# An eight-core bag-of-words network: tile 0's first piece of y inside tile 1's last chunk, and x prepared tile by tile

## The diff under test

VectorE prepares x for tile 0 alone, and for tile 1 after tile 0's second codes. Tile 0's highs of chunks 0 and 1 go ahead of tile 1's first counts, chunk 3's highs after its last ones; three dummy products instead of one stand ahead of them. ScalarE casts chunk 3 after tile 1's second sign, and VectorE takes the sign of group 10 instead of 9, after the lows of chunk 2. In the last two chunks tile 0's transposes and its first piece of y stand inside tile 1's first layer. b1 is added by ScalarE for half 0 and by VectorE for half 1. Tile 1's y has two pieces, not three.

```diff
@@ -53,11 +53,11 @@
     BUFS = 3
 
     CODED = [[(0, 3 * GR), (3 * GR, P)], [(0, 2 * GR), (2 * GR, P)]]
-    CUTS = [[0, 300, C], [0, 295, 460, C]]
+    CUTS = [[0, 300, C], [0, 340, C]]
     PIECES = [(t, cuts[i], cuts[i + 1]) for t, cuts in enumerate(CUTS) for i in range(len(cuts) - 1)]
 
 
-    SIGN_DVE = [2 * GROUPS - 3]
+    SIGN_DVE = [2 * GROUPS - 2]
     W_FIRST = 4
 
     ctx = ExitStack()
@@ -106,7 +106,7 @@
         high_copied = sem("high_copied")
         h_ready = sem("h_ready")
         ht_done = sem("ht_done")
-        ht_ready = sem("ht_ready")
+        ht_ready = [sem(f"ht_ready{c}") for c in range(DC)]
         y_done = sem("y_done")
         y_ready = sem("y_ready")
         stored = sem("stored")
@@ -198,20 +198,22 @@
 
             def add_b1(t):
                 act.wait_ge(b1_landed, 16)
-                for c in range(DC):
-                    act.wait_ge(ht_done, DC * t + c + 1)
-                    nc.scalar.activation(ht_sb[:, t, c, :], ht_bank(t, c), ACT.Identity,
-                                         bias=b1_sb[:, c:c + 1]).then_inc(ht_ready, 1)
+                act.wait_ge(ht_done, DC * t + 1)
+                nc.scalar.activation(ht_sb[:, t, 0, :], ht_bank(t, 0), ACT.Identity,
+                                     bias=b1_sb[:, 0:1]).then_inc(ht_ready[0], 1)
 
             split_high(0)
             split_high(1)
             for n in range(GROUPS):
                 sign(n)
             split_high(2)
-            for n in range(GROUPS, 2 * GROUPS):
+            sign(GROUPS)
+            sign(GROUPS + 1)
+            split_high(3)
+            for n in range(GROUPS + 2, 2 * GROUPS):
                 if n not in SIGN_DVE:
                     sign(n)
-            for c in range(3, NCH):
+            for c in range(4, NCH):
                 split_high(c)
             copy_high(0)
             add_b1(0)
@@ -227,33 +229,35 @@
                 ins.then_inc(prep, 1)
                 return steps[0]
 
-            def wrap_index():
-
-                x, w, y = x_sb[0:M, :], wrap[0:M, :], index[0:M, :]
+            def wrap_index(t):
+
+                rows = slice(t * P, (t + 1) * P)
+                x, w, y = x_sb[0:M, rows], wrap[0:M, rows], index[0:M, rows]
                 dve.wait_ge(prep, step(nc.vector.tensor_scalar(w, x, 0.0, float(vocab + 1), ALU.is_lt, ALU.mult)))
                 dve.wait_ge(prep, step(nc.vector.scalar_tensor_tensor(y, x, float(vocab), w, ALU.min, ALU.add)))
 
-            def make_places():
-
-                y, yy = index[0:M, :], wrap[0:M, :]
+            def make_places(t):
+
+                rows = slice(t * P, (t + 1) * P)
+                y, yy = index[0:M, rows], wrap[0:M, rows]
 
                 n = step(nc.vector.scalar_tensor_tensor(yy, y, LOW_BITS + LANE_BITS + 3, y,
                                                         ALU.logical_shift_left, ALU.bitwise_or))
-                lane = step(nc.vector.tensor_scalar(place[0:M, 0, :, 0], y, 32 - LOW_BITS - LANE_BITS,
+                lane = step(nc.vector.tensor_scalar(place[0:M, 0, rows, 0], y, 32 - LOW_BITS - LANE_BITS,
                                                     32 - LANE_BITS, ALU.logical_shift_left, ALU.logical_shift_right))
                 dve.wait_ge(prep, n)
 
-                low = step(nc.vector.tensor_scalar(place[0:M, LANE_PAIRS, :, 0], yy, LOW_BITS + LANE_BITS,
+                low = step(nc.vector.tensor_scalar(place[0:M, LANE_PAIRS, rows, 0], yy, LOW_BITS + LANE_BITS,
                                                    INT_SIGN | (64 * SLICE_PAIRS - 1),
                                                    ALU.arith_shift_right, ALU.bitwise_and))
                 dve.wait_ge(prep, lane)
-                pair = step(nc.vector.tensor_scalar(place[0:M, 0, :, 1], place[0:M, 0, :, 0], 32, None,
+                pair = step(nc.vector.tensor_scalar(place[0:M, 0, rows, 1], place[0:M, 0, rows, 0], 32, None,
                                                     ALU.bitwise_xor))
                 dve.wait_ge(prep, low)
-                step(nc.vector.tensor_scalar(place[0:M, LANE_PAIRS, :, 1], place[0:M, LANE_PAIRS, :, 0], 32, None,
+                step(nc.vector.tensor_scalar(place[0:M, LANE_PAIRS, rows, 1], place[0:M, LANE_PAIRS, rows, 0], 32, None,
                                              ALU.bitwise_xor))
                 dve.wait_ge(prep, pair)
-                n = step(nc.vector.tensor_scalar(place[0:M, 1, :, :], place[0:M, 0, :, :], 64, None,
+                n = step(nc.vector.tensor_scalar(place[0:M, 1, rows, :], place[0:M, 0, rows, :], 64, None,
                                                  ALU.bitwise_xor))
                 dve.wait_ge(prep, n)
 
@@ -300,6 +304,13 @@
                     nc.vector.tensor_tensor(half, h_ps[:, t, D + c * P:D + (c + 1) * P], half,
                                             ALU.add).then_inc(h_ready, 1)
 
+            def add_b1(t):
+
+                dve.wait_ge(b1_landed, 16)
+                dve.wait_ge(ht_done, DC * t + DC)
+                nc.vector.tensor_scalar(ht_sb[:, t, 1, :], ht_bank(t, 1), b1_sb[:, 1:2], None,
+                                        ALU.add).then_inc(ht_ready[1], 1)
+
             def add_b2(n):
                 t, first, last = PIECES[n]
                 dve.wait_ge(b2_landed, 16)
@@ -310,26 +321,33 @@
             nc.vector.memset(one[:, :], 1).then_inc(one_made, 1)
             dve.wait_ge(one_made, 1)
             dve.wait_ge(x_landed, 16)
-            wrap_index()
-            make_places()
+            wrap_index(0)
+            make_places(0)
             order = [(t, r0, r1) for t in range(TILES) for r0, r1 in CODED[t]]
             made = {}
             for n, group in enumerate(order):
 
                 if group not in made:
                     made[group] = make_planes(*group)
-                if 1 <= n < len(order) - 1:
+                if n == 2:
                     made[order[n + 1]] = make_planes(*order[n + 1])
                 make_codes(*group, made[group])
+                if n == 1:
+                    wrap_index(1)
+                    make_places(1)
             split_low(0)
             split_low(1)
+            split_low(2)
             for n in SIGN_DVE:
                 sign(n)
-            for c in range(2, NCH):
+            for c in range(3, NCH):
                 split_low(c)
             add_low(0)
+            add_b1(0)
+            add_b2(0)
             add_low(1)
-            for n in range(len(PIECES)):
+            add_b1(1)
+            for n in range(1, len(PIECES)):
                 add_b2(n)
 
         @block.tensor
@@ -379,63 +397,77 @@
                     nc.tensor.matmul(h_ps[:, t, D:2 * D], hits[:, t, k, :], w1_parts[:, k, 1, :],
                                      start=False, stop=False, skip_group_check=True)
 
-            def first_layer(t, c):
+            def first_layer(t, c, part=slice(None)):
                 pe.wait_ge(low_made, c + 1)
-                for k in range(CUT[c], CUT[c + 1]):
+                for k in range(CUT[c], CUT[c + 1])[part]:
                     last = nc.tensor.matmul(h_ps[:, t, :], hits[:, t, k, :],
                                             w1_parts[:, k, :, :].rearrange("p a d -> p (a d)"),
                                             start=(k == 0), stop=(k == KT - 1), skip_group_check=True)
-                if c == NCH - 1:
+                if k == KT - 1:
                     last.then_inc(first_done, 1)
 
-            def transposes(t):
+            def transpose(t, c):
+                pe.wait_ge(h_ready, DC * t + c + 1)
+                nc.tensor.transpose(ht_bank(t, c), h_sb[:, t, c * P:(c + 1) * P], ident[:, :]).then_inc(ht_done, 1)
+
+            def half_piece(n, c, a=0, b=None):
+
+                t, first, last = PIECES[n]
+                b = last - first if b is None else b
+                pe.wait_ge(w2_landed, 16)
+                pe.wait_ge(ht_ready[c], t + 1)
+                mm = nc.tensor.matmul(y_bank(n)[:, a:b], ht_sb[:, t, c, :], w2_sb[:, c, first + a:first + b],
+                                      start=(c == 0), stop=(c == DC - 1), skip_group_check=True)
+                if c == DC - 1 and b == last - first:
+                    mm.then_inc(y_done, 1)
+
+            def second_layer(n):
                 for c in range(DC):
-                    pe.wait_ge(h_ready, DC * t + c + 1)
-                    nc.tensor.transpose(ht_bank(t, c), h_sb[:, t, c * P:(c + 1) * P], ident[:, :]).then_inc(ht_done, 1)
-
-            def second_layer(n):
-                t, first, last = PIECES[n]
-                pe.wait_ge(w2_landed, 16)
-                pe.wait_ge(ht_ready, DC * (t + 1))
-                for c in range(DC):
-                    mm = nc.tensor.matmul(y_bank(n), ht_sb[:, t, c, :], w2_sb[:, c, first:last],
-                                          start=(c == 0), stop=(c == DC - 1))
-                mm.then_inc(y_done, 1)
+                    half_piece(n, c)
 
             pe.wait_ge(ident_made, 2)
```

(43 more changed lines are left out.)

## The computation

```python
B, M, N, D, C = (1024, 100, 5000, 256, 625)
bipr = jnp.zeros((b, n + 1), jnp.float32)          # b = x.shape[0], n = N
bipr = bipr.at[jnp.arange(b)[:, None], x].set(1.0) # x: [b, 100] indices
bipr = bipr[:, :-1]
h = bipr @ W1.T + b1                               # W1 [256, 5000]
return h @ W2.T + b2                               # W2 [625, 256]
```

## Where the time went without the edit

| | |
|---|---|
| time, median of 3 | 47.23 us (46.99 to 47.34) |
| profiled execution, own time | 47.12 us |
| its span, slowest core | 45.3 us (cores 44.7 to 45.3) |
| PE busy | 37.9 us (84%) |
| DVE busy | 28.3 us (62%) |
| ACT busy | 22.2 us (49%) |
| chain of waits, by engine | PE 59%, DVE 22%, DMA 5%, ACT 3% |

### Its profile

How to read it: one execution, slowest core, us unless ns; L and a number is a source line. 1 busy time by engine, 2 the same in 40 slices (tenths; PEclk the granted TensorE clock), 3 DMA queues, 4 the chain that set the end, 5 groups by cost and what they waited for, 6 DMA issues and landing times.

```text
span 45.3 us, 958 instructions; the slowest of 8 cores (44.7 to 45.3 us)
## 1 busy us (share of the span) xinstructions
PE 37.9 (84%) x392; PEld 31.2 (69%) x392; DVE 28.3 (62%) x66; ACT 22.2 (49%) x29; POOL 0.7 (2%) x6
## 2 busy tenths in 40 slices
PE   0699995699999999699999999999999999991000
PEld 0578883695959998488888888888867867790000
DVE  0029999999999969959999790982021044463000
ACT  3700503199999999999945809710035035000000
POOL 3200000000000000000000000000000000000000
PEclk9999999999999999999999999999999999999999
DMA  0289979710027899899999989840000000335300
GB/s 0 65 186 253 136 195 325 242 76 14 0 29 163 220 278 343 264 293 271 235 351 293 235 294 338 317 176 22 0 0 0 0 0 0 136 122 191 117 0 0
DMA packets 2978, 7.00 MB, mean 154 GB/s; under 512 B 442, under 2 KB 1182, under 8 KB 2974
## 3 DMA queue, kind: packets, MB, share of 16 engines
q1 hardware_dynamic: 2974, 6.95, 53.8%
HBM read 6.31 MB, written 0.64 MB: 153 GB/s over the span
## 4 chain that ended last, share of the span: by engine, by line
PE 59%; DVE 22%; DMA 5%; ACT 3%; issue 1%; DVEq 0%
PE h_ps L385 37%; DVE codes L277 12%; PE counts L401 8%; PE counts L358 7%; DMA x_sb<-x_t 5%; DVE planes L261 4%; ACT hits L192 3%; PE h_ps L372 3%; PE counts L394 2%; PE h_ps L401 1%; PE h_ps L379 1%; DVE index L234 1%; DVE wrap L240 1%; DVE place L256 1%; DVE y_sb L307 1%
## 5 line engine op out<-in xcount | busy, mean ns | idle before, releaser
L385 PE MATMUL h_ps<-w_parts,hits 128*128 128x512 f32 x72 | 17.1, 393 | 0.4 <-ACT hits L192 0.4
L385 PEld LDWEIGHTS h_ps<-w_parts,hits 128*128 128x128 f32 x72 | 13.4, 189 | 3.2 <-ACT hits L192 0.6
L186 ACT ACTIVATE w_parts<-w_raw 128x1024 fp32r<-128x1024 f32 (+1 forms) x11 | 10.5, 986 | 7.7 <-DMA w_raw<-w_lanes 7.7
L292 DVE TENSOR_TENSOR w_parts<-w_raw,w_parts 128x1024 fp32r<-128x1024 f32 (+1 forms) x11 | 12.0, 1126 | 2.3 <-ACT w_parts L186 2.3
L192 ACT ACTIVATE hits<-counts 128x960 fp32r<-128x960 f32 (+1 forms) x11 | 8.8, 893 | 1.1 <-PE counts L358 1.0
L358 PEld LDWEIGHTS counts<-codes 100*128 100x128 fp8e4 x256 | 6.8, 95 | 2.3 <-DVE codes L277 2.1
L340 PE MATMUL h_ps<-ident 128*128 128x256 f32 x22 | 7.0, 473 | 1.5 <-POOL ident L179 1.5
L358 PE MATMUL counts<-codes 100*128 100x40 fp8e4 x256 | 7.3, 179 | 1.2 <-DVE codes L277 0.9
L277 DVE TENSOR_SCALAR codes<-planes 100x288 int32<-100x288 int32 (+6 forms) x32 | 8.1, 336 | 0.0
L340 PEld LDWEIGHTS h_ps<-ident 128*128 128x128 f32 x22 | 5.0, 241 | 2.4 <-POOL ident L179 1.5
L300 DVE TENSOR_TENSOR h_sb<-h_ps,h_sb 128x128 f32<-128x128 f32 x4 | 1.0, 286 | 5.5 <-ACT h_sb L197 5.5
(11 more groups left out here) (23 smaller groups left out, 9.6 us busy)
## 6 DMA issues: line engine op xcount, KB each, us to landing
w_raw<-w_lanes SPq DMA_DIRECT2D x9, 512.0 KB, 7.8
w_sb<-w_t SPq DMA_DIRECT2D x1, 625.0 KB, 10.8
w_raw<-w_lanes SPq DMA_DIRECT2D x2, 256.0 KB, 4.7
b_sb<-b SPq DMA_DIRECT2D x1, 312.5 KB, 10.7
y<-y_sb SPq DMA_DIRECT2D x2, 82.5 KB, 3.3
y<-y_sb SPq DMA_DIRECT2D x1, 162.5 KB, 2.2
y<-y_sb SPq DMA_DIRECT2D x1, 150.0 KB, 2.3
y<-y_sb SPq DMA_DIRECT2D x1, 147.5 KB, 2.7
```

What stands on the lines that cost most here:

```text
L186: nc.scalar.activation(high_of(c), landed_of(c), ACT.Copy).then_inc(high_made, 1)
L292: nc.vector.tensor_tensor(low_of(c), landed_of(c), high_of(c).bitcast(fp32), ALU.subtract).then_inc(low_made, 1)
L385: last = nc.tensor.matmul(h_ps[:, t, :], hits[:, t, k, :], w1_parts[:, k, :, :].rearrange("p a d -> p (a d)"), start=(k == 0), stop=(k == ...
```

## Measured

Run time went up by 0.56%.

| | before | after |
|---|---|---|
| time, median of 16 runs each | 47.31 us (46.99 to 47.63) | 47.60 us (47.25 to 47.87) |
| ratio | | 1.0056 (95%: 1.0032 to 1.0079) |
| profiled execution, own time | 47.12 us | 47.70 us |
| its span, slowest core | 45.3 us | 45.9 us |
| last VectorE addition ends, mean of 8 cores | 41.40 us | 42.53 us |

The change makes the kernel 0.26 us slower. The last two lines are read from each core's timeline (the end of the last addition of b2, and the core's span less that). They show more than the total does: the arithmetic ends 1.13 us later on the average core, and the stores after it take 0.88 us less.

A forecast was written before the change was run, and what follows sets the result against it. TensorE, busy almost without a break from 13 to 41 us, was taken to set the end, with VectorE's codes feeding it before 16 us. Terms 0.5 - 0.4 + 0.2 + 0.25 + 0.15, taken as 0.6, gave 47.8 us, range 46.9 to 48.4.

The forecast's parts named there:

- the forecast's sum of 0.7 us: Whole kernel: 0.5 - 0.4 + 0.2 + 0.25 + 0.15, about 0.7 us slower, taken as 0.6 for overlapping waits.
- Half-width operations cost two thirds of full ones: VectorE's preparation of x: 128 elements about 0.14 us against 0.21 for 256; about 1.6 us twice, 0.8 us more.
- About 0.5 us of that delay reaches TensorE: Tile 1's second codes come 0.8 us later; TensorE had taken them up 0.28 us after they were ready.
- the early codes of tile 0 buy little: Tile 0's codes come 0.8 us earlier, but its six ScalarE signs still end near 13 us; dummy products fill that time.
- The 0.36 us gap at tile 1's last signs goes: TensorE after tile 1's counts: chunk 3's highs and three chunks of lows now cover the 0.36 us wait.
- the last count waits 0.2 us: Chunk 3's cast of about 1 us among ScalarE's signs delays group 8's sign, so TensorE's last count waits about 0.2 us.
- chunk 3 in halves costs 0.25 us: Tile 0's chunk 3 on TensorE as two 256-column halves: 1.16 us where 0.91 sufficed, 0.25 us more.
- The front's four terms: TensorE before the end part: codes' delay 0.5, covered gap -0.4, last count's wait 0.2, chunk 3's halves 0.25 us.
- At the end nothing is gained by moving tile 0's first piece: Last chunks: TensorE already runs through tile 0's first piece without a gap, so moving it gains no time there.
- The last addition grows by 0.15 us: Kernel's end: last addition grows from 165 to 285 columns, about 0.15 us; last store grows, one store fewer goes out.

The follow-up runs named there:

- the whole end part alone: Kernel before plus tile 0's first piece inside tile 1's last chunk, b1 added by two engines, tile 1's y in two pieces: 46.53 us, ratio 0.9952.

## Looking back

### Why the prediction was right in its direction and twice too large

The prediction was 47.8 us, 0.6 us more than before, with "slower by over 1%" as the likeliest outcome (0.46); the change costs 0.26 us (ratio 1.0056, 1.0032 to 1.0079), which is within 1%. **The main cause of the slower time is the front: tile 1's first counts start at 14.1 to 14.5 us instead of 13.0 to 13.2 on every core, and that part of the change alone costs 0.68 us (ratio 1.0146, 1.0083 to 1.0208). The cut of tile 1's y into two pieces instead of three, alone worth 0.45 us (ratio 0.9904, 0.9866 to 0.9941), gives a good part of it back.** The front is the preparation of x tile by tile with the new order of TensorE's and ScalarE's work up to the last chunks; the runs of single parts were each compared with the kernel before on one chip, apart from the two whole kernels. Against the forecast's sum of 0.7 us, the front cost 0.13 us more, the new order at the end about 0.23 us more, and the cut 0.60 us less: that the time came within 0.3 us of the forecast owes something to misses of opposite sign.

- *Half-width operations cost two thirds of full ones, so that preparing x in two goes costs 0.8 us more and brings tile 1's codes later.* Right, and a little low. The operations took 0.13 us over 128 elements and 0.21 over 256, and the last codes ended at about 16.4 us instead of 15.35, a delay of 1.0 us. "VectorE: DVE Perf Modes" of the Trainium skill, in its section on the TRN2 errata, says that such operations carry a fixed extra cost each, whatever their width; the trace agrees, as the time does not halve with the width (0.35, 0.21 and 0.13 us for 512, 256 and 128 elements).
- *About 0.5 us of that delay reaches TensorE, and the early codes of tile 0 buy little, since its signs still end near 13 us.* As a size it fits, as a cause it is half the truth. The signs had ended at 13.8 to 14.0 us before; with the change they end at 13.1 to 13.6 us, latest where TensorE's opening dummy products still ran when the codes were ready. With the new order kept and x prepared at once, the codes came 1.0 us earlier and the kernel took 1.8% more than before, not less. Chunks 0 and 1 of tile 0's highs stand ahead of tile 1's counts and wait for tile 0's last sign, at 13.6 us on the slowest core; the last count waits for the sign of group 8, behind the cast of chunk 3. In this order tile 0's early codes are what helps, as its signs then end 0.29 us earlier on the slowest core and 0.5 us earlier in the mean of the eight. In the old order the late codes do cost: with the preparation alone and the clock kept up by dummy products the kernel took 1.06 us more, part of it from the dummy products on two late cores, and the last addition of the other six came 0.7 to 1.0 us later. The change joins two delays of which each alone is enough to hold tile 1's counts back (1.06 us for the one, 0.83 us for the other together with the end part); they overlap rather than add.
- *The 0.36 us gap at tile 1's last signs goes, the last count waits 0.2 us, chunk 3 in halves costs 0.25 us.* The gap went. The last count waited 0.4 us, and the halves took 0.57 us for the highs and 0.47 us for the lows, 1.04 us against 0.91, so 0.13 us more. The front's four terms gave 0.55 us in all; with the front alone the kernel took 0.68 us more and the last addition came 0.60 us later.
- *At the end nothing is gained by moving tile 0's first piece.* Right that it gains nothing, but it costs, and no term stood for it. With the whole end part alone the last addition ended at 41.83 us, with only the cut of tile 1's y at 41.54 us, so the new order costs about 0.3 us there; it was not run by itself. The piece had covered the copy, addition and transpose of tile 1's h; moved ahead of the last two products, it leaves the transpose's weight load to wait 0.2 us for the addition and TensorE to stand idle 0.2 us for b1.
- *The last addition grows by 0.15 us, the last store grows, and one store fewer goes out.* The first is right: 0.14 us with the cut alone, against a trace of the kernel before from the other comparison. **This is the step that missed the most: the stores were given no term.** From the last addition to the end of the span the mean of the cores fell from 3.61 to 2.73 us, though the last store grew from 82.5 to 142.5 KB. The sum had +0.15 us for the cut, and measured alone it is -0.45 us.

What in the cut shortens the stores stays open. Rows that would have pointed to it were on the page before: the two stores of 82.5 KB took 3.3 us from issue to landing (the median), those of 147.5 to 162.5 KB 2.2 to 2.7 us. The stores of tile 1, on the page before and then on the page of the run with the cut alone (KB each, us to landing; the slowest core of each):

```profile
y<-y_sb SPq DMA_DIRECT2D x2, 82.5 KB, 3.3
...
y<-y_sb SPq DMA_DIRECT2D x1, 147.5 KB, 2.7
```

```profile
y<-y_sb SPq DMA_DIRECT2D x1, 170.0 KB, 2.1
...
y<-y_sb SPq DMA_DIRECT2D x1, 142.5 KB, 2.6
```

The slowest store of each core took 3.0 to 3.5 us before and 2.0 to 3.0 us after; with the cut alone it took 2.0 to 2.6 us, and with three pieces in the runs beside it on the same chip 2.4 to 3.1 us. Fewer stores at the very end, longer row segments (285 instead of 165 columns) or the wider spacing of the issues could each do it; they were changed together by the one line, and no run parts them.

### What to carry to other kernels

Price the end of a kernel by what comes after the last arithmetic too: a smaller last store need not land sooner, and the landing times by store on the page show it. Before work is pulled ahead into another engine's idle time, look for what it covered where it stood, and for whose result it will wait where it goes. Where two parts of a change delay the same point, undo each alone before blaming one: here putting the preparation of x back gained nothing, since the new order held the same point back.

### What the runs showed of the hardware

With x prepared tile by tile and the old order of work, TensorE stood idle for 1.7 to 2.0 us on seven of eight cores, after some 10 us of nearly constant work. On each of them its granted clock fell to 0.5 (1.2 GHz), 0.6 to 2.0 us after it had begun to work again; on one of them it was down from 14.8 to 18.2 us. The eighth core, idle for 0.93 us, kept 1.0. Five dummy products in place of one kept the clock at 1.0 in that stretch on all cores and gave back 0.97 us of 48.67 (0.78 us by the medians). "TensorE: Matmul & The Clock Gate" of the Trainium skill, Part 1, names these two levels and has the lower one follow idleness, and the runs agree with both.

The kernel ended sooner behind a last store of 142.5 KB than behind one of 82.5 KB that followed close on two others: the cores' mean stretch from the last addition to the end was 2.5 to 2.8 us in the three runs of parts with two pieces against 3.1 to 3.2 us in the three with three, and 2.7 against 3.6 us in the traces of the change and of the kernel before.
